# 128-row expert blocks in quads, and the ranks moved to the end of the choosing round

## The edit

The blocks are 128 rows instead of 256 (`R0`), and an iteration of the feed-forward takes four of them (a quad: two halves h of 128 lanes' work, each with two blocks a), so it still moves 512 rows; 80 quads replace 96 pairs. In a quad the inward product is eight matmuls of 128x64 by 128 columns (four of 256 columns before) and the outward one eight of 64x64 by 256 columns (four of 64x128 before), each written as one call in the source. Load, store, turn-out and copy-out are each one instruction for the whole quad, and the turn-out is on ScalarE alone. VectorE copies four experts' weights per quad. The sum with the shared experts goes through one buffer (`base`) that is stored to `mid` and loaded again. In `feed_order` the units, weights and sums are dealt out anew. In the first attention the ranks of a step stand at the end of the round two after its own start, and its 32 scatters in one piece in the next.

```diff
-R0 = 2 * P
-PAIRS0 = (NT * K0 // R0 + E0) // 2
-ROWS0 = 2 * PAIRS0 * R0
+R0 = P
+QUADS0 = -(-(NT * K0 // R0 + E0 - 1) // 4)
+ROWS0 = 4 * QUADS0 * R0
+CLEAR = 16
...
 SEQUENCE0 = [
-    ("x1t", 1, 0), ("x1t", 1, 1), ("ln2", 2, 0), ("put", 4, 1), ("qk", 0, 0),
+    ("x1t", 1, 0), ("x1t", 1, 1), ("ln2", 2, 0), ("put", 3, 0), ("put", 3, 1), ("qk", 0, 0),
...
-    ("ret", 0, 0), ("rank", 3, 0), ("put", 3, 0), ("mt", 1, 0), ("v", 0, 1), ("kt", 0, 0),
+    ("ret", 0, 0), ("mt", 1, 0), ("v", 0, 1), ("kt", 0, 0),
...
-    ("pv", 1, 3), ("wout", 1, 1), ("ln1", 0, 0),
+    ("pv", 1, 3), ("wout", 1, 1), ("ln1", 0, 0), ("rank", 2, 0),
 ]
...
-            most = [(NB * P * K0 * (n + 1) // R0 + E - 1) // 8 + 1 for n in range(STEPS)]
+            most = [(NB * P * K0 * (n + 1) // R0 + E - 1) // CLEAR + 1 for n in range(STEPS)]
...
-    units(18)
-    for j in range(PAIRS0):
-        order.append(("pair", j))
-        if 0 < j <= 6 * STEPS:
-            order.append(("weigh", j - 1))
+    units(FIRST_UNITS)
+    for j in range(QUADS0):
+        order.append(("quad", j))
+        if to_send:
+            order.append(("send", to_send.pop()))
         if j < begun:
-            units(1 if j % 6 == 5 else 0)
+            if j:
+                weights(1)
+            units(0 if j % 3 == 0 else 1)
         else:
-            units(1)
+            weights(1)
+            units(1 if j % 2 else 0)
         if j >= begun + 2:
             sums(1)
...
         def load_base(pool, s):
-            pool.wait_ge(stored[s % NA], 16 * (s // NA))
-            pool.dma_start(acc[s % NA], by_step[s * P:(s + 1) * P]).then_inc(acc_in[s % NA], 16)
+            pool.wait_ge(base_sent, 16 * (s + 1))
+            if s >= NA:
+                pool.wait_ge(stored[s % NA], 16 * (s // NA))
+            pool.dma_start(acc[s % NA], out_by_step[s * P:(s + 1) * P]).then_inc(acc_in[s % NA], 16)
...
+            def turn_out(j):
+                act.wait_ge(x_full, j + 1)
+                move(xt[:, j % 2].rearrange("p h t c n -> p h (t c n)"), xp[:]).then_inc(xt_done, 1)
...
             def stage(j):
-                if j >= NW:
-                    dve.wait_ge(y_full, 2 * (j - NW) + 2)
-                for h in range(2):
-                    lanes = slice(h * H0, (h + 1) * H0)
-                    e = dve.value_load(plan_i[0:1, j, h:h + 1], min_val=0, max_val=E0 - 1)
-                    nc.vector.tensor_copy(w1s[:, j % NW, h], w1[:, :, bass.ds(e * H0, H0)]).then_inc(staged, 1)
-                    nc.vector.tensor_copy(w2s[lanes, j % NW],
+                _, chosen = nc.values_load_multi_w_load_instructions(plan_i[0:1, j, :], engines=[mybir.EngineType.DVE],
+                                                                     min_val=0, max_val=E0 - 1)
+                if j >= NW1:
+                    dve.wait_ge(h_full, j - NW1 + 1)
+                for g, e in enumerate(chosen):
+                    nc.vector.tensor_copy(w1s[:, j % NW1, g // 2, g % 2], w1[:, :, bass.ds(e * H0, H0)]).then_inc(staged, 1)
+                if j >= NW2:
+                    dve.wait_ge(y_full, j - NW2 + 1)
+                for g, e in enumerate(chosen):
+                    lanes = slice(g // 2 * H0, (g // 2 + 1) * H0)
+                    nc.vector.tensor_copy(w2s[lanes, j % NW2, g % 2],
                                           w2[lanes].rearrange("p e n -> p (e n)")[:, bass.ds(e * (DM + 1), DM + 1)])\
                         .then_inc(staged, 1)
...
             def inward(j):
...
-                for c in range(KC):
-                    for h in range(2):
-                        ins = mm(hp[h * H0:(h + 1) * H0, 0:R0], w1s[:, j % NW, h, c], xt[:, j % 2, h, c],
-                                 start=c == 0, stop=c == KC - 1)
+                for a in range(2):
+                    rows = slice(a * H0, (a + 1) * H0)
+                    for c in range(KC):
+                        for h in range(2):
+                            ins = mm(hp[h * H0:(h + 1) * H0, a * R0:(a + 1) * R0].rearrange("p (t n) -> p t n", t=2),
+                                     w1s[:, j % NW1, h, a, c], xt[:, j % 2, h, :, c, rows], start=c == 0,
+                                     stop=c == KC - 1)
...
             def outward(j):
...
                 for t in range(2):
-                    for h in range(2):
-                        lanes = slice(h * H0, (h + 1) * H0)
-                        if j and t == 0:
-                            pe.wait_ge(y_done[h], j)
-                        ins = mm(yp[h][:, t * DM:(t + 1) * DM], ht[lanes, j % 2, t * P:(t + 1) * P],
-                                 w2s[lanes, j % NW, 0:DM], start=True, stop=True)
+                    for a in range(2):
+                        rows = slice(a * H0, (a + 1) * H0)
+                        for h in range(2):
+                            lanes = slice(h * H0, (h + 1) * H0)
+                            ins = mm(yp[rows, h, t * DM:(t + 1) * DM], ht[lanes, j % 2, a, t * H0:(t + 1) * H0],
+                                     w2s[lanes, j % NW2, a, 0:DM], start=True, stop=True)
```

More of the change, by code:

```diff
@@ L335, in clearing @@
             if n < 3:
-                return [(0, at) for at in blanks(0)[(n * 10 + 2) // 3:((n + 1) * 10 + 2) // 3]]
+                return [(0, at) for at in blanks(0)[n * 2:(n + 1) * 2]]
             return [(n - 2, at) for at in blanks(n - 2)] if n - 2 < STEPS else []
@@ L1123 @@
 AHEAD = 3
+FIRST_UNITS = 18
 def feed_order():
-    begun = (PAGES_OF_STEP[0] + 1) // 2
-    order, unit, eighth = [], [0], [0]
+    begun = -(-PAGES_OF_STEP[0] // 4)
+    order, unit, eighth, weigh, to_send = [], [0], [0], [0], []
     def units(n):
         for _ in range(n):
-            s = unit[0] // UNITS - 1
-            if unit[0] <= TOTAL and (unit[0] % UNITS or s < 3 or eighth[0] > (s - 1) * K0 + 4):
+            if unit[0] <= TOTAL:
                 order.append(("unit", unit[0]))
+                if to_send:
+                    order.append(("send", to_send.pop()))
                 if unit[0] and unit[0] % UNITS == 0:
                     order.append(("base", unit[0] // UNITS - 1))
+                    to_send.append(unit[0] // UNITS - 1)
                 unit[0] += 1
@@ L1144, in sums @@
         for _ in range(n):
-            if eighth[0] < STEPS * K0 and ("base", eighth[0] // K0) in order:
+            if eighth[0] < STEPS * K0:
                 order.append(("sum", eighth[0]))
@@ L1149, in sums, with weights @@
                 eighth[0] += 1
[L1151 to L1155 removed]
+    def weights(n):
+        for _ in range(n):
+            if weigh[0] < 6 * STEPS:
+                order.append(("weigh", weigh[0]))
+                weigh[0] += 1
+    units(FIRST_UNITS)
+    for j in range(QUADS0):
+        order.append(("quad", j))
+        if to_send:
+            order.append(("send", to_send.pop()))
         if j < begun:
[L1157 to L1159 removed]
+            if j:
+                weights(1)
+            units(0 if j % 3 == 0 else 1)
+        else:
+            weights(1)
+            units(1 if j % 2 else 0)
         if j >= begun + 2:
@@ L1187, in bank @@
             return ctx.enter_context(nc.psum_tensor(f"e_{name}", [P, 512], F32))
-        xp = [bank(f"xp{h}") for h in range(2)]
+        xp = ctx.enter_context(nc.psum_tensor("e_xp", [P, 2, 512], F32))
         hp = bank("hp")
-        yp = [bank(f"yp{h}") for h in range(2)]
+        yp = ctx.enter_context(nc.psum_tensor("e_yp", [P, 2, 512], F32))
         sp_h = bank("sp_h")
@@ L1242, in feed_phase @@
         weighed = sem("weighed")
-        routed_in = [sem(f"routed_in{k}") for k in range(2)]
+        routed_in = sem("routed_in")
         stats_done, mv_done, ve_done, rstd = sem("stats_done"), sem("mv_done"), sem("ve_done"), sem("rstd")
@@ L1283, in gather @@
                 for n in range(NY):
-                    pool.wait_ge(sent[n], 32 * len(range(n, (PAGES_OF_STEP[s] + 1) // 2, NY)))
+                    pool.wait_ge(sent[n], 16 * len(range(n, -(-PAGES_OF_STEP[s] // 4), NY)))
+            if k == 1:
+                load_base(pool, s)
             if s >= 1 and k == 4:
                 scale(pool, s - 1)
[L1287 to L1290, removed]
+            if s >= 1 and k == 7:
+                store(pool, s - 1)
             if c >= NG:
@@ L1387, in _ @@
             load_shared(1)
-            for s in range(2):
-                load_acc(s)
+            load_rows(0)
             load_w2(1)
             def load_route(s):
-                sp.dma_start(routed[:, s % 2], route[s].rearrange("a p n -> p a n")).then_inc(routed_in[s % 2], 16)
+                sp.dma_start(routed[:], route[s].rearrange("a p n -> p a n")).then_inc(routed_in, 16)
             load_route(0)
             shared = 2
[L1397 to L1402, removed]
-            for kind, n in order:
-                if kind == "pair":
-                    if n + NX < PAIRS:
-                        load_pair(n + NX)
+            for kind, n in order:
+                if kind == "quad":
```

(65 more changed lines are left out.)

120 lines of the change are left out of this document (61 added, 59 removed).

## The program it belongs to

```python
x = layernorm(x + retention(x, Wq, Wk, Wv, Wo))             # 8 heads
x = layernorm(x + cross_attention(x, ctx, W_out, b_out))    # 16 heads of 16
probs = softmax(x @ router_w + router_b)                    # 64 experts
tw, ti = top_k(probs, 8);  tw = tw / sum(tw)
routed = sum over e of cw[e] * (silu(x @ w1[e] + b1[e]) @ w2[e] + b2[e])   # w1 256 x 64, w2 64 x 256
shared = sum over 2 of (silu(x @ sw1 + sb1) @ sw2 + sb2)                   # hidden 512 each
x = layernorm(x + routed + shared)
```

## The kernel as it stood

| What | Value |
|---|---|
| median of three runs | 2432.71 us |
| profiled execution, its own time | 2425.57 us |
| its span | 2423.8 us |
| PE busy | 1889.0 us (78%) |
| PEld busy (weight loads, beside PE) | 1444.8 us (60%) |
| DVE busy | 1190.6 us (49%) |
| POOL busy | 768.8 us (32%) |
| ACT busy | 615.9 us (25%) |
| mean granted TensorE clock | 0.851 |
| PE's share of the chain that ended last | 64% |
| list loads `e_x` and result stores `e_y` | 192 each, 256.0 KB |
| clears of `lists` | 24 of 2048.0 KB |

### Profiler output for the unedited kernel

One profiled execution on the slowest core, in us unless ns is written; L12 is line 12 of the kernel. 1 busy time (PEld: TensorE's weight loads), 2 busy tenths in 40 slices (PEclk: granted clock), 3 DMA queues, 4 the chain that ended last, 5 costly groups with the idle time before them and its releaser, 6 DMA issues.

```text
span 2423.8 us, 48732 instructions
## 1 busy us (share of the span) xinstructions
PE 1889.0 (78%) x19529; PEld 1444.8 (60%) x19529; DVE 1190.6 (49%) x2878; ACT 615.9 (25%) x1019; POOL 768.8 (32%) x896
## 2 busy tenths in 40 slices
PE   4897875876762499987679895688988749999995
PEld 2674653654541266554445553477767649999995
DVE  3464543543433026745535454566655543465654
ACT  1231211221210035533323332244333311111110
POOL 0013335235337500035554456412232220123223
PEclk9897877877765699988789898798888769999998
DMA  9513423314325947866766566421110032223322
GB/s 334 194 49 117 142 86 128 125 62 155 114 92 182 253 139 272 290 211 207 250 204 216 196 222 213 145 97 37 45 54 36 28 117 70 68 88 97 103 88 77
DMA packets 241420, 339.60 MB, mean 140 GB/s; under 512 B 28475, under 2 KB 168495, under 8 KB 240431
## 3 DMA queue, kind: packets, MB, share of 16 engines
q1 hardware_dynamic: 208607, 245.74, 30.9%
q0 software_dynamic: 32592, 90.74, 11.7%
HBM read 161.41 MB, written 174.98 MB: 139 GB/s over the span
## 4 chain that ended last, share of the span: by engine, by line
PE 64%; issue 10%; another core or an unknown queue 9%; DVE 6%; ACT 4%; DMA 3%; POOL 2%; SPq 1%; DVEq 0%; POOLq 0%; ACTq 0%
PE d_gp L1942 5%; PE d_up L1942 5%; PE d_yp L1954 5%; PE bank L1069 4%; PE e_sp_h L1605 4%; PE wide L1054 4%; PE e_sp_y L1614 3%; PE e_yp L1593 3%; PE wide L1057 3%; PE e_xp L1570 3%; PE e_hp L1582 3%; PE bank L1077 3%; PE wide L1041 2%; ACT pt L546 2%
## 5 line engine op out<-in xcount | busy, mean ns | idle before, releaser
L1294 POOL DMA_INDIRECT big<-results,slots x256 | 250.4, 978 | 445.9 <-DMA results<-e_y 286.0
L738 DVE RECIPROCAL rden<-bank 128x256 f32<-128x256 f32 x64 | 112.2, 1754 | 195.0 <-PE bank L1069 169.3
L488 POOL DMA_INDIRECT lists<-big,slots x160 | 154.7, 967 | 105.4 <-DVE slots L830 57.0
L449 POOL TENSOR_TENSOR rs<-mv,eps 128x4 f32<-128x4 f32 x32 | 6.6, 207 | 529.5 <-DVE mv L595 529.5
L546 ACT ACTIVATE pt<-wide 77x2048 f32<-77x2048 f32 x64 | 119.9, 1874 | 196.4 <-PE wide L1057 195.4
L1439 DVE COPY e_xt<-e_xp 128x512 f32<-128x512 f32 x96 | 65.9, 687 | 189.2 <-remote 132.1
L1605 PE MATMUL e_sp_h<-e_sx,e_sw 128*128 128x512 f32 x256 | 136.3, 656 | 24.3 <-ACT e_sh L1459 23.2
L1570 PE MATMUL e_xp<-e_ident,e_x 128*128 128x128 f32 x768 | 112.3, 286 | 51.7 <-issue 40.5
L1942 PEld LDWEIGHTS d_gp<-d_xt,d_ws 128*128 128x128 f32 x1136 | 139.5, 194 | 4.5 <-issue 1.0
L731 DVE TENSOR_REDUCE peak<-wide 128x16 f32<-128x1232 f32 x64 | 92.2, 1441 | 100.4 <-remote 50.6
L1942 PE MATMUL d_gp<-d_xt,d_ws 128*128 128x128 f32 x1136 | 140.1, 277 | 0.6 <-issue 0.6
(11 more groups left out here) (270 smaller groups left out, 3804.6 us busy)
## 6 DMA issues: line engine op xcount, KB each, us to landing
lists<-zero SPq DMA_DIRECT2D x24, 2048.0 KB, 16.2
e_x<-lists SPq DMA_DIRECT2D x192, 256.0 KB
results<-e_y SPq DMA_DIRECT2D x192, 256.0 KB
d_x<-lists SPq DMA_DIRECT2D x71, 128.0 KB
results<-d_y SPq DMA_DIRECT2D x71, 128.0 KB
e_w<-in_L_w SPq DMA_DIRECT2D x2, 4096.0 KB
x<-in_x SPq DMA_DIRECT2D x8, 512.0 KB, 5.6
xt<-in_x_t SPq DMA_DIRECT2D x32, 128.0 KB, 3.2
```

The costliest lines, as they stand in the source:

```text
L488: pool.indirect_dma_start(out=lists, out_offset=bass.IndirectOffsetOnAxis(ap=slots[:, b, i, k:k + 1], axis=0), in_=z2[i % 3][:, b, :], in_ ...
L738: step(nc.vector.reciprocal(rden[:, p % 2], ps[:, KC * P:]))
L1294: pool.indirect_dma_start(out=picked[:, c % NG, b, :], out_offset=None, in_=results[0:(PAGES_OF_STEP[s] + 1) // 2 * 2 * R0, :], in_offset= ...
```

## Forecast, written ahead of the run

With gathers, TensorE's 5.4 us per iteration was taken as the bound, just above GpSimd's floor of about 5. Gains of 12, 55 and 5 us made 72 us off: 2,360 us predicted, between 2,305 and 2,415.

## Timing with the edit

Slower: a run takes 0.80% more time than it did.

The changed kernel takes 2453.35 us (median of 30 runs, 2439.95 to 2467.26); the kernel before takes 2434.04 us in the same series (30 runs). The ratio is 1.0080, 95% interval 1.0064 to 1.0096: the change makes the kernel slower by 19 us, where 72 us less were forecast. The profiled execution of the changed kernel took 2452.42 us with a span of 2450.3 us, 26.5 us more than the span before; the profile of the kernel before (2425.57 us) lies 8 us under that kernel's median, so some 7 of these 26.5 us are the spread from run to run.

A forecast was written before the change was run, and what follows sets the result against it.

The forecast's parts named there:

- the gain of 55 us in the stretch with gathers: First feed-forward once gathers run: an iteration takes 6.9 us instead of 7.9, gaining 55 us over 56 iterations.
- step boundaries: Stretch with gathers: allowance that lifts an iteration from 5.4 us of TensorE work to the 6.9 us forecast.
- The work that leaves that stretch: Stretch with gathers: shared units move forward, from one per iteration to one in two.
- A quad's cost on TensorE: Feed-forward: inward and outward estimated at 1.3 and 1.4 us, so 3.7 us for a quad against 3.3 for a pair.
- the 12 us forecast: First stretch, ahead of the gathers: 40 pairs with 6 units in 156 us become 24 quads and 16 units in 144.
- The strongest way to a slower time: Feed-forward: outward tiles do not overlap, doubled copies hold iterations up; 2 us on 80 quads, about 2,520 us; slower: 0.09.
- The start of the feed-forward's blocks: First shared matmuls, held back 25.22 us: scatters that end earlier free queues, counted as 5 us gained.

## Looking back

### Why the prediction was wrong

The forecast was 72 us faster; measured is 19 us slower, ratio 1.0080 (1.0064 to 1.0096).

**Main cause: the gain of 55 us in the stretch with gathers did not come, because beside the gathers TensorE pays for the number of its matmuls and not only for their work.** The prediction took TensorE's work at full rate as the limit of an iteration, 5.4 us after the change, and let the iteration fall from 7.9 to 6.9 us with the shared units that move forward. The stretch, from the 41st pair or the 25th quad to the last outward matmul, went from 450.2 to 464.4 us instead. While GpSimd issues indirect DMAs in a row, TensorE's instructions come one or a few at a time, 1.4 to 2.1 us apart in the trace of the changed kernel, without a semaphore to wait for. The change raises the matmuls of an iteration from 24 to 40, and those of the stretch, units included, from 1817 to 2565, so there are more of them to bring through.

With nothing of the change but its cutting of the matmuls, put into the kernel before, that stretch grew by 30 us and the kernel took 2454.48 us against 2432.70 (ratio 1.0076, 1.0046 to 1.0107). That is as much as the whole change lost, though the change also gains 19.5 us ahead of the gathers and loses about 30 us at its two ends. With the gathers replaced by plain DMAs of the same size, the stretch took 316.7 us in the changed kernel and 340.6 us in the one before: there the lighter work shows, with 24 us. The indirect DMAs thus cost 148 us after and 110 us before the change, and the 38 us between the two turn a gain of 24 us into a loss of 14. That the instructions' number is what costs is shown; that their spacing does it, and not the granted clock, which falls with it (0.871 before, 0.833 with the cutting alone), is argued.

The sign was there: between 1100 and 1480 us of the kernel before, TensorE sat idle for 16.5 us ahead of its inward matmuls with nothing to wait for ("issue"), and for 35.4 us ahead of the transposes:

```profile
L1570 PE MATMUL e_xp<-e_ident,e_x 128*128 128x128 f32 x384 | 59.3, 293 | 38.7 <-issue 35.4 <-DVE e_xt L1439 1.4 <-DMA e_x<-lists 1.2
```

The prediction put the difference between TensorE's work and the iteration down to step boundaries.

**The work that leaves that stretch was forecast too large.** The prediction has a shared unit in every pair there, and one in every second quad after the change, 28 units fewer in 56 iterations. In the trace 40 units stand in the 56 iterations before and 27 after, with three more behind the last outward matmul: ten move forward, three only behind the end. At full rate (3.1 us for a pair, 3.01 for a quad, 3.45 for a unit) TensorE's work there falls from 312 to 262 us, by 50 us, where the forecast had 1.35 us in each of 56 iterations, 76 us. Even with plain DMAs only 24 of the 50 show, in part because the changed kernel's TensorE then waits 19.1 us for copies of weights and 16.5 us for the lists' loads, the other's 1.6 and 7.1.

**A quad's cost on TensorE was forecast too high.** The prediction took 3.7 us against 3.3 for a pair, by twice the instructions. At full rate the 16 inward and 16 outward instructions take 1.09 us each, as 8 larger ones did (1.08 and 1.13), and a quad 3.01 us. The Trainium skill, "TensorEngine Tiling (Array Packing)", section "Tiling Modes", lists 64x64 as four independent tiles that load weights and multiply in parallel; the 1.09 us for 16 outward matmuls of 64x64 agree with it. So the first stretch gained more than the 12 us forecast: 154.7 to 135.2 us.

**The strongest way to a slower time was named wrongly.** It was that the 64x64 tiles do not overlap and the doubled weights' copies hold up each iteration. They do overlap, and in the first stretch VectorE waits for TensorE, not the other way round. The second half came true in small, beside the gathers: there TensorE waited 16.6 us for the copies, 0.9 us before the change, and not 2 us in each of 80 iterations.

**The start of the feed-forward's blocks was forecast 5 us earlier and came 15.5 us later.** The hold ahead of the first shared matmuls did shrink, from 25.22 to 21.58 us, but it began 12.7 us later. The last slots of the first attention were written at 778.8 us instead of 767.4, and the first quads' loads stand in SyncE's order behind the second base, which is complete only with the 16th unit: they were issued at 900.65 us. With these loads put ahead, the transposes began 119.2 us behind the last slots instead of 127.2. For the attention's part no cause is shown, and its 11.4 us are no larger than the spread between profiles of the same code (9 to 11 us): with its old order back, one profile has the transposes at 885.0 us, but the time, at a ratio of 1.0133 (1.0077 to 1.0190), is no better than the changed kernel's.

**The handover to the next attention was not in the forecast at all.** The units as dealt out leave three of them running behind the last outward matmuls, and the last base is stored to HBM before the next attention may begin: 18.1 us from the last outward to its first instruction, where the kernel before took 3.5. With three units moved into the stretch with gathers and the loads above put ahead, the handover took 8.0 us and the ratio fell from 1.0080 to 1.0030.

**The added waits are not the cause as far as is known.** GpSimd's 44.2 us of waiting for the layer norm ahead of a step's store and VectorE's 28.3 us of waiting for the base (the stored sum with the shared experts) look like the culprits in the list of waits. With plain DMAs both stand in the kernel's order still, and the stretch is 148 us shorter. With the base loaded earlier and the store put behind the gathers, GpSimd waited 33 us longer for the sums and 18.3 us for the base's store instead, and the kernel got slower still, 1.0205 (1.0157 to 1.0253), so they were moved and never taken out.

### What to carry to other kernels

Price a stretch by the rate that its own rows show: where an engine shows idle time for "issue" beside another engine's indirect DMAs, count its instructions as well as its work. Cutting matmuls into packed tiles was free where TensorE was fed, and cost 30 us beside gathers, so the two stretches need two prices. Count from the order of jobs how many really stand in a stretch before pricing what leaves it. When jobs are dealt out anew, look at what then stands behind the last one and ahead of the first one in each queue.

### What the runs showed of the hardware

- Beside runs of indirect DMAs from GpSimd (about 1.0 us each, 0.3 us apart, 128 rows of 1 KB) TensorE's instructions came one or a few at a time, 1.4 to 2.1 us apart, without a wait; beside plain DMAs of the same bytes, 0.56 us each, from the same engine, TensorE had no idle time of that kind.
- The mean granted clock, a mix of full and half, is lower where TensorE is held up so: 0.87 in the kernel before from 1050 to 1490 us, 0.83 there with the matmuls cut (1050 to 1520), 0.80 in the changed kernel from 1050 to 1500, 0.94 in that one (1050 to 1340) with plain DMAs.
- What slows TensorE's instructions stays open. The Trainium skill, "Runtime: NRT & Kernel Launch", section "Instruction fetch mechanics", says that the sequencer fetches its instructions ahead by DMA and that this is mostly hidden; the trace has those DMAs, and none looks held up: in the changed kernel's stretch with gathers the busier of the two instruction queues moved 20 packets of 16 KB, the longest in 1.83 us, and 21 with plain DMAs, the longest in 1.61 us. Whether a fetch was asked for late no run here tells.
- Sixteen fp32 matmuls of 64x64 by 256 columns took 1.09 us, as long as eight of 64x128 (1.13 us).
